# A gated attention block after a GRU: a new order of the head step, and p's low half on VectorE

### Which function is being tuned?

```python
x = x + _L0_cond_ref(cond_2048, x, W_ih, W_hh, b_ih, b_hh)      # GRU, 128 time steps
# the second block, x is [16, 128, 256]
ada = (timestep_embed @ ada_w + ada_b)[:, None, :]
shift1, scale1, gate1, shift2, scale2, gate2 = jnp.split(ada, 6, axis=-1)
x1 = _ln(x) * (1.0 + scale1) + shift1
qkv = (x1 @ qkv_w + qkv_b).reshape(Bc, Tc, 3, H, DH)
q, k, v = (qkv[:, :, 0], qkv[:, :, 1], qkv[:, :, 2])
attn = jnp.einsum('bthd,bshd->bhts', q, k) * DH ** (-0.5)
attn = jax.nn.softmax(attn, axis=-1)
attn_out = jnp.einsum('bhts,bshd->bthd', attn, v).reshape(Bc, Tc, INNER)
attn_out = attn_out @ out_w + out_b
x = x + gate1 * attn_out
x2 = _ln(x) * (1.0 + scale2) + shift2
h = jax.nn.gelu(x2 @ ffn_w1 + ffn_b1, approximate=False)
x = x + gate2 * (h @ ffn_w2 + ffn_b2)
# the outer call: x = x + this block's result
```

### Which lines change?

The order of a head step is new on TensorE (attention product of head d-3 after the key product), on ScalarE and on VectorE (normalization work between the query's low half and the softmax's reciprocal). V's split on GpSimd waits for the negation of the row maximum of the step, and has four buffers. The gate is no longer a ScalarE pass: the bias is added to the residual's input on GpSimd, and VectorE multiplies and adds straight from PSUM, one sequence a step. p's low half is made on VectorE as the last operation of the step. The last two blocks of V are stored by pairs of heads. Left out below are the declarations of buffers and semaphores.

```diff
--- before.py
+++ after.py
@@ -63,9 +63,8 @@
                 place[at] = len(order)
                 at += 1
             order.append((n, pair))
-    order += [(NBL - 2, pair) for pair in range(PAIRS // 2)] + [(NBL - 1, pair) for pair in range(PAIRS // 2)]
-    order += [(NBL - 2, pair) for pair in range(PAIRS // 2, PAIRS)]
-    order += [(NBL - 1, pair) for pair in range(PAIRS // 2, PAIRS)]
+    order += [(NBL - 2, 0), (NBL - 2, 1), (NBL - 1, 0), (NBL - 1, 1)]
+    order += [(n, pair) for pair in range(2, PAIRS) for n in (NBL - 2, NBL - 1)]
     return order, place
 
 
@@ -95,12 +94,12 @@
 
 ROWS_AT, BACK_AT = 13, 17
 
-GATE, RESIDUAL = {4: 0, 6: 1}, {5: 0, 7: 1}
+FIRST, RESIDUAL = {2: 0, 3: 1}, {4: 0, 5: 1, 6: 2, 7: 3}
 FORWARD, BACK, HIGH = {7: 0, 8: 1}, {12: 0, 13: 1}, {14: 0, 15: 1}
 ROW_TILES = {3: (0, 0), 4: (0, 1), 5: (1, 0), 6: (1, 1)}
 STATS, CENTRE, MODULATE = {8: 0, 9: 1}, {11: 0, 12: 1}, {13: 0, 14: 1}
 VAR = 10
-REST, SUM, LOW = {9: 0, 10: 1}, {12: 0, 13: 1}, {0: 0, 1: 1}
+REST, SUM, LOW = {7: 0, 8: 1}, {12: 0, 13: 1}, {0: 0, 1: 1}
 
 SUMS = {4: slice(0, 5), 7: slice(5, BS)}
 MOD_FROM = 3
@@ -147,8 +146,8 @@
         aT_hi = sb("aT_hi", [P, 2, N], f16)
         aT_lo = sb("aT_lo", [P, 2, N], f16)
         v_full = sb("v_full", [P, 2, N])
-        v_hi = sb("v_hi", [P, 3, N], f16)
-        v_lo = sb("v_lo", [P, 3, N], f16)
+        v_hi = sb("v_hi", [P, 4, N], f16)
+        v_lo = sb("v_lo", [P, 4, N], f16)
         mx = sb("mx", [P, QUAD])
         nmx = sb("nmx", [P, QUAD])
         den = sb("den", [P, QUAD])
@@ -361,8 +360,16 @@
             store_values(NBL - 4, 1)
             store_values(NBL - 3, 0)
             store_values(NBL - 3, 1)
-            store_values(NBL - 2, 0)
-            store_values(NBL - 1, 0)
+
+            def store_last(pair):
+
+                scalar, vector = taken(VITEMS.index((NBL - 1, pair)))
+                sp.wait_ge(v_act, scalar)
+                sp.wait_ge(v_dve, vector)
+                side, at = pair // (PAIRS // 2), pair % (PAIRS // 2) * VP
+                for n in (NBL - 2, NBL - 1):
+                    sp.dma_start(v_spill[n * BS:(n + 1) * BS, :, pair * VP:(pair + 1) * VP].rearrange("t b c -> b t c"),
+                                 v_rows[:, n % 2, side, at:at + VP]).then_inc(v_last[pair % 4], 16)
 
             def turn(d):
 
@@ -375,24 +382,32 @@
             def load_values(d):
 
                 g, head = d // H, d % H
+                if d < H:
+                    sp.wait_ge(v_last[head // 2 % 4], 32 * (head // (2 * 4) + 1))
                 if d > 1:
                     sp.wait_ge(v_l, d - 1)
                 sp.dma_start(v_full[:, d % 2, :].rearrange("p (j c) -> p j c", j=QUAD),
                              v_spill[:, g * QUAD:(g + 1) * QUAD, head * DH:(head + 1) * DH]).then_inc(v_in[d % 2], 16)
 
-            for n in (NBL - 2, NBL - 1):
-                sp.wait_ge(v_out[n % 2][0], 16 * (NBL // 2))
+            store_last(0)
+            for n in (NBL - 4, NBL - 3):
+                sp.wait_ge(v_out[n % 2][0], 16 * (NBL // 2 - 1))
             load_values(0)
             load_values(1)
-            for d in range(HEADS):
-                turn(d)
+            store_last(1)
+            store_last(2)
+            turn(0)
+            load_values(2)
+            store_last(3)
+            for d in range(1, HEADS):
                 if d + 2 == H // 2:
-                    for n in (NBL - 2, NBL - 1):
-                        sp.wait_ge(v_out[n % 2][1], 16 * (NBL // 2))
+                    for n in (NBL - 4, NBL - 3):
+                        sp.wait_ge(v_out[n % 2][1], 16 * (NBL // 2 - 1))
                 if d + 2 < HEADS:
                     load_values(d + 2)
-                if 0 < d < 3:
-                    store_values(NBL - 3 + d, 1)
+                turn(d)
+                if d + 3 < PAIRS:
+                    store_last(d + 3)
 
             for g in range(NG - 1):
                 sp.wait_ge(f_out, g * QUAD + QUAD)
@@ -467,10 +482,16 @@
                 quad = slice(g * QUAD, (g + 1) * QUAD)
                 gtt(x2_lo[:, k, quad, :], yf[:, :, k, :], x2_hi[:, k, quad, :], sub).then_inc(ln_lo, 1)
 
+            def bias_first(g, k):
+
+                quad = slice(g * QUAD, (g + 1) * QUAD)
+                gtt(xr_v[:, k, quad, :, :], xr_v[:, k, quad, :, :],
+                    by_block(gbo[:, k, quad].unsqueeze(2).broadcast_to([P, QUAD, T])), add).then_inc(first_ok, 1)
+
             def bias_rest(g, k):
 
                 quad = slice(g * QUAD, (g + 1) * QUAD)
-                pool.wait_ge(o_res, KD * (g + 1))
+                pool.wait_ge(o_res, QUAD * (g + 1))
                 gtt(xr_v[:, k, quad, :, :], xr_v[:, k, quad, :, :],
                     by_block(gb2[:, k, quad].unsqueeze(2).broadcast_to([P, QUAD, T])), add).then_inc(rest_a, 1)
 
@@ -481,27 +502,28 @@
                 gtt(xr_v[:, k, quad, :, :], xr_v[:, k, quad, :, :], by_block(xr2[:, k, quad, :]), add
                     ).then_inc(rest_ok, 1)
 
-            def prob_low(d):
-                pool.wait_ge(p_h, d + 1)
-                gtt(p_lo[:, d % 2, :], flat_prob[d % 2], p_hi[:, d % 2, :], sub).then_inc(p_l, 1)
-
             def value_split(d):
 
                 pool.wait_ge(v_in[d % 2], 16 * (d // 2 + 1))
-                if d > 2:
-                    pool.wait_ge(a_mm, d - 2)
-                nc.gpsimd.tensor_copy(v_hi[:, d % 3, :], v_full[:, d % 2, :]).then_inc(v_h, 1)
+                if d > 3:
+                    pool.wait_ge(a_mm, d - 3)
+                nc.gpsimd.tensor_copy(v_hi[:, d % 4, :], v_full[:, d % 2, :]).then_inc(v_h, 1)
                 pool.wait_ge(v_h, d + 1)
-                gtt(v_lo[:, d % 3, :], v_full[:, d % 2, :], v_hi[:, d % 3, :], sub).then_inc(v_l, 1)
+                gtt(v_lo[:, d % 4, :], v_full[:, d % 2, :], v_hi[:, d % 4, :], sub).then_inc(v_l, 1)
 
             value_split(0)
-            for d in range(HEADS):
+            value_split(1)
+            pool.wait_ge(ada_ok, 4)
+            for d in range(1, HEADS):
                 g, i = d // H, d % H
-                prob_low(d)
                 if d + 1 < HEADS:
+                    pool.wait_ge(s_nm, d + 1)
                     value_split(d + 1)
-                if d >= H and (d + 1) % H == VAR:
-                    norm_rstd(d // H - 1)
+                pool.wait_ge(s_pn, d + 1)
+                if i in FIRST:
+                    bias_first(g, FIRST[i])
+                if g > 0 and i + 1 == VAR:
+                    norm_rstd(g - 1)
                 if g > 0 and i in REST:
                     bias_rest(g - 1, REST[i])
                 if g > 0 and i in SUM:
@@ -719,7 +741,7 @@
 
             def norm_rows(g):
 
-                pe.wait_ge(o_res, KD * (g + 1))
+                pe.wait_ge(o_res, QUAD * (g + 1))
                 pe.wait_ge(ln_y, 2 * g)
                 for j in range(QUAD):
                     for k in range(KD):
@@ -740,9 +762,7 @@
 
             def pair_rows(g, pair):
 
-                pe.wait_ge(o_res, KD * g + pair + 1)
-                if pair == 0:
-                    pe.wait_ge(o_gated, KD * (g + 1))
+                pe.wait_ge(o_res, QUAD * (g + 1))
                 for i in range(2 * KD):
                     mm = nc.tensor.transpose(out_bank(g, pair)[:, i * P:(i + 1) * P],
                                              xr2[:, i % KD, g * QUAD + 2 * pair + i // KD, :], ident[:, :])
@@ -812,7 +832,7 @@
                     pe.wait_ge(a_l, d)
                 for j in range(QUAD):
                     c = slice(j * T, (j + 1) * T)
-                    mm = product(bank[5][:, c], (v_hi[:, d % 3, c], v_lo[:, d % 3, c]),
+                    mm = product(bank[5][:, c], (v_hi[:, d % 4, c], v_lo[:, d % 4, c]),
                                  (pT_hi[:, d % 2, j, :], pT_lo[:, d % 2, j, :]), j == 0, True)
                 mm.then_inc(a_mm, 1)
 
@@ -866,11 +886,11 @@
                 if which == 0:
                     pe.wait_ge(lb_lo, NBL)
                 tall_parts(tall_rest, 0, which, last).then_inc(ready, 1)
+            value_item(VTAIL + 5)
             tall_parts(tall_rest, 1, 1, before)
             tall_parts(tall_rest, 1, 0, last).then_inc(q_mm, 1)
             tall_parts(tall_rest, 1, 1, last).then_inc(k_mm, 1)
-            for i in range(VTAIL + 5, VTAIL + 7):
-                value_item(i)
+            value_item(VTAIL + 6)
             scores(0)
             for i in range(VTAIL + 7, VTAIL + 11):
                 value_item(i)
@@ -884,18 +904,18 @@
             value_item(VTAIL + 14)
             queries(3)
             scores(2)
-            attend(0)
             value_item(VTAIL + 15)
             value_item(VTAIL + 16)
             keys(3)
+            attend(0)
             value_item(VTAIL + 17)
             value_item(VTAIL + 18)
             queries(4)
-            attend(1)
             scores(3)
             for d in range(LAG, HEADS):
                 g, i = d // H, d % H
                 keys(d)
+                attend(d - 3)
```

(79 more changed lines are left out.)

### What does the profiler show before the change?

One profiled execution on the slowest core, in us unless ns is written; L12 is line 12 of the kernel. 1 busy time (PEld: TensorE's weight loads), 2 busy tenths in 40 slices (PEclk: granted clock), 3 DMA queues, 4 the chain that ended last, 5 costly groups with the idle time before them and its releaser, 6 DMA issues.

```text
span 758.5 us, 23585 instructions
## 1 busy us (share of the span) xinstructions
PE 718.8 (95%) x9324; PEld 498.7 (66%) x9324; DVE 532.8 (70%) x1423; ACT 470.0 (62%) x1621; POOL 289.6 (38%) x326
## 2 busy tenths in 40 slices
PE   6899999999999999799999999999999999999997
PEld 5688999899999976455555555555555555544555
DVE  5667666666676676377777889778897888834643
ACT  4445556655655555467667766776667677666453
POOL 0222222222222220554454466555665646520040
PEclk9889999999999999899999999999999999999999
DMA  6221444344433425444343345544433444310001
GB/s 233 94 80 45 128 113 115 101 127 122 119 101 93 110 69 119 120 106 91 98 98 98 84 88 89 92 100 88 91 98 85 93 90 98 87 27 28 29 2 56
DMA packets 116262, 70.17 MB, mean 93 GB/s; under 512 B 72075, under 2 KB 108087, under 8 KB 116151
## 3 DMA queue, kind: packets, MB, share of 16 engines
q1 hardware_dynamic: 115575, 67.09, 36.0%
q10 hardware_dynamic: 576, 1.57, 0.6%
HBM read 32.98 MB, written 18.87 MB: 68 GB/s over the span
## 4 chain that ended last, share of the span: by engine, by line
PE 78%; DVE 12%; ACT 4%; issue 3%; DMA 2%; POOL 0%; SPq 0%; DVEq 0%; ACTq 0%
PE bank L526 18%; PE bank L528 17%; PE bank L527 17%; PE bank L631 11%; PE bank L546 5%; PE bank L639 5%; DVE nmx L1323 3%; ACT prob L1048 2%; DVE mx L1320 2%; DVE prob L1329 1%; DVE four L1339 1%; DVE xn L1314 1%; PE bank L533 1%; DVE h_hi L1250 1%; DMA pT_lo<-p_lo 1%
## 5 line engine op out<-in xcount | busy, mean ns | idle before, releaser
L1048 ACT ACTIVATE prob<-bank,nmx 128x128 f32<-128x128 f32 x256 | 90.5, 368 | 76.9 <-DVE nmx L1323 76.9
L486 POOL TENSOR_TENSOR p_lo<-prob,p_hi 128x512 f16<-128x512 f32 x64 | 74.7, 1168 | 154.2 <-ACT p_hi L1041 150.9
L631 PE MATMUL bank<-h_hi,whh_hi 128*128 128x16 f16 x1536 | 111.6, 174 | 6.9 <-DVE h_hi L1250 6.6
L432 POOL TENSOR_TENSOR w_lo<-stage,w_hi 128x320 f16<-128x320 f32 x64 | 52.1, 814 | 155.4 <-DVE h_lo L1255 152.9
L631 PE MATMUL bank<-h_hi,whh_lo 128*128 128x16 f16 x1536 | 108.8, 172 | 0.4 <-issue 0.4
L631 PEld LDWEIGHTS bank<-h_hi,whh_hi 128*128 128x128 f16 x1536 | 92.7, 97 | 17.3 <-DVE h_hi L1250 16.1
L526 PE MATMUL bank<-y_hi,w_hi 128*128 128x512 f16 x248 | 94.8, 382 | 3.6 <-DVE four L1334 3.4
L527 PE MATMUL bank<-y_hi,w_lo 128*128 128x512 f16 x248 | 94.3, 380 | 0.0
L528 PE MATMUL bank<-y_lo,w_hi 128*128 128x512 f16 x248 | 94.2, 380 | 0.0
L631 PEld LDWEIGHTS bank<-h_hi,whh_lo 128*128 128x128 f16 x1536 | 91.3, 97 | 1.1 <-issue 0.7
L1238 DVE TENSOR_TENSOR_SCAN npre<-zr,bank 128x64 f32<-128x64 f32 x128 | 36.7, 287 | 58.8 <-ACT zr L993 57.3
(11 more groups left out here) (153 smaller groups left out, 2158.4 us busy)
## 6 DMA issues: line engine op xcount, KB each, us to landing
v_spill<-v_rows SPq DMA_DIRECT2D x32, 512.0 KB, 3.9
v_full<-v_spill SPq DMA_DIRECT2D x64, 256.0 KB, 2.9
stage<-in_weights SPq DMA_DIRECT2D x16, 640.0 KB, 4.1
x<-in_x SPq DMA_DIRECT2D x16, 128.0 KB, 4.0
out<-xr SPq DMA_DIRECT2D x3, 512.0 KB, 3.1
xr<-in_ada_r SPq DMA_DIRECT2D x1, 1024.0 KB, 7.7
pT_hi<-p_hi SPq DMA_TRANSPOSE x64, 2.5
pT_lo<-p_lo SPq DMA_TRANSPOSE x64, 2.5
```

The costliest lines, as they stand in the source:

```text
L432: gtt(w_lo[:, j * PC:(j + 1) * PC], stage[:, r % 2, i * PC:(i + 1) * PC], w_hi[:, j * PC:(j + 1) * PC], sub).then_inc(piece_lo, 1)
L486: gtt(p_lo[:, d % 2, :], flat_prob[d % 2], p_hi[:, d % 2, :], sub).then_inc(p_l, 1)
L631: nc.tensor.matmul(out(m0 + m), half[:, k, (m0 + m) * P:(m0 + m + 1) * P], h_hi[:, k * B:(k + 1) * B, 1], start=False, stop=False, skip_gr ...
L1048: op = nc.scalar.activation(prob[:, d % 2, j, :], bank[3][:, j * T:(j + 1) * T], ACT.Exp, bias=nmx[:, j:j + 1], scale=SCALE, accum_out=den ...
```

### How long did it take before?

| | |
|---|---|
| time, median of 3 runs (lowest, highest) | 756.67 us (756.54, 760.99) |
| the profiled execution | 760.32 us, span 758.5 us |
| busy: PE, PEld, DVE, ACT, POOL | 718.8, 498.7, 532.8, 470.0, 289.6 us |
| chain that ended last, by engine | PE 78%, DVE 12%, ACT 4%, issue 3%, DMA 2% |
| row maximum (L1320), mean of one | 688 ns |
| p's low half on GpSimd (L486), mean of one | 1168 ns |
| V's low half on GpSimd (L495), mean of one | 1156 ns |

### What did the forecast say?

The head-step stage was to be bound by VectorE and TensorE together at some 5.35 to 5.45 us a step; savings of 17 us in 48 steps and 2 us in about 12 before them gave 738.0 us, range 731 to 751.

### What happened to the run time?

The kernel now needs 3.8% less time.

The changed kernel takes 728.31 us (median of 4 runs, 727.95 to 729.12) against 756.61 us before (median of 4, 756.16 to 760.99): ratio 0.9615, 95% interval 0.9579 to 0.9651, 28.3 us less. The forecast was 738.0 us, range 731 to 751.

The account below looks back on a forecast made before the run.

Parts of the forecast that it names:

- one cause: Head steps: gaps of about 0.4 us every second step come from nmx taking 1.13 us beside V's split, otherwise 0.17.
- late query low half: Head steps: slow nmx makes the query's low half late for the query product, matching where gaps stand.
- late key low half: Head steps: slow nmx makes the key's low half late for the scores, matching where gaps stand.
- the size of VectorE's cycle: Head steps: with p's low half VectorE's chain takes 5.3 to 5.6 us a step, about as long as TensorE.
- 1 to 2 us a group for variance and modulation: Head steps: each group's variance and modulation adds 1 to 2 us to steps of some 5.35 to 5.45 us.
- 17 us for 48 steps and 2 us for 12: Head steps: 48 with normalization work save about 0.35 us each, the 12 or so before them 0.2 us each.
- More slack for the query's low half: Head steps: attention product ahead of the query product gives the query's low half about 0.7 us more slack.
- normalization in the wait for the exponentials: Head steps: normalization moves into VectorE's wait for the exponentials; no separate size given.
- the residual without its ScalarE pass: Head steps: the residual loses its pass through ScalarE; no separate size given.
- The feared way to the other side: p's low half waits for ScalarE; VectorE's cycle at 6.0 us loses 0.2 us a step, 769 us.

### Why the prediction had the main cause right and the gain too small

**The main cause of the gain: V's split on GpSimd no longer meets the negation of the row maximum (nmx) on VectorE.** The prediction read the gaps of about 0.4 us in every second step as one cause, nmx taking 1.13 instead of 0.17 us beside V's split. That was right. With nothing but the split held until nmx is done, the kernel before took 734.60 us instead of 757.72, which is 23.1 us. With GpSimd's waits for nmx and for the normalized p taken out of the changed kernel, it took 755.96 us instead of 728.31. The meeting itself, in the kernel before:

```profile
...
501.00 0.17 DVE L1323 TENSOR_SCALAR nmx<-mx 128x4 f32<-128x4 f32 x1
...
501.17 1.16 POOL L495 TENSOR_TENSOR v_lo<-v_full,v_hi 128x512 f16<-128x512 f32 x1
...
505.48 0.61 POOL L493 CAST v_hi<-v_full 128x512 f16<-128x512 f32 x1
...
506.17 1.16 POOL L495 TENSOR_TENSOR v_lo<-v_full,v_hi 128x512 f16<-128x512 f32 x1
...
506.22 1.13 DVE L1323 TENSOR_SCALAR nmx<-mx 128x4 f32<-128x4 f32 x1
...
```

In the first step nmx starts 0.17 us ahead of V's low half and takes 0.17 us. In the second it starts 0.05 us behind it, and ends at 507.35 where V's low half ends at 507.33. The whole trace of the kernel before says the same: 34 of its 64 negations took over 0.2 us, each of them ended 0.02 to 0.03 us behind an operation of GpSimd, and for 33 of them that was V's low half. The Trainium skill, "SBUF — State Buffer", SBUF: two separate sides, says that VectorE and GpSimd share a pair of ports that is locked for a whole instruction, by a VectorE operation in a two-port mode or with two SBUF inputs, and that the other blocks. The ends 0.02 to 0.03 us apart agree with it.

**How 1 us on VectorE becomes 0.7 us on TensorE.** From the end of nmx two ways lead to the scores: over the query's low half and TensorE's query and attention products, and over the exponentials, the normalized p and the key's low half. The prediction had the late query low half delay the query product, and the late key low half delay the scores. The trace of the kernel before bears out both. In the step with the late nmx above, L1334 is the query's low half, L1339 the key's, y_hi the query product and the last row the scores:

```profile
...
507.27 0.74 DVE L1334 SCALAR_TENSOR_TENSOR four<-bank,small,four 128x512 f16<-128x512 f32 x1
...
508.06 0.10 PEld L526 LDWEIGHTS bank<-y_hi,w_hi 128*128 128x128 f16 x1 [0.51 <-DVE four L1334]
...
509.75 0.74 DVE L1339 SCALAR_TENSOR_TENSOR four<-bank,small,four 128x512 f16<-128x512 f32 x1
...
510.59 0.22 PE L526 MATMUL bank<-four 128*128 128x128 f16 x1 [0.39 <-issue]
...
```

Between 330 and 620 us TensorE paused by 0.1 us or more ahead of the scores 31 times, and each time the scores began 0.10 to 0.11 us after the key's low half had ended, though the rows name only "issue". By the starts of its matmuls TensorE lost 0.18 us before the query product and 0.55 us before the scores of such a step; with the plain step behind it that made 11.19 us, where two plain steps make 10.46. With nothing but the split held no wait for the query's low half is left in this stretch.

**The step that failed first: the size of VectorE's cycle.** The prediction added up VectorE's operations with p's low half to 5.3 to 5.6 us a step, said that VectorE and TensorE would bind together at 5.35 to 5.45 us, and charged 1 to 2 us a group for variance and modulation. Measured were 5.23 us in plain steps (ten steps from 341.56 to 393.89) and 86.0 and 85.8 us for the 16 steps of a group with normalization work, 5.37 a step. TensorE's own products nearly fill that: 18 matmuls of 512 columns with starts 0.2155 us apart and 24 of 128 columns at 0.0556 us make 5.21 us, and with 16 transposes a group, 0.11 us each, 16 steps make 85.2 us. The Trainium skill, "TensorE: Matmul & The Clock Gate", Wait — 56ns, not 53.3ns?, gives start-to-start times of 215.7 and 55.6 ns for these two shapes at full clock; the trace agrees. The term that was too long is VectorE's four operations behind the reciprocal: they were priced at their durations, 0.66 to 0.74 us, and start 0.60 to 0.66 us apart. Normalization work fits into VectorE's wait for the exponentials. In the traces the 44 steps from head 19 on gained 19.5 us and the 16 before them 4.2, where 17 us for 48 steps and 2 us for 12 were forecast: 4.7 us of the miss.

**The step that failed second, and the larger one: what happens at the head of the stage.** The prediction gave nothing, and no reason, for the new order of V's last projections and their storing by pairs. In the kernel before, V of head 0 came back so late that GpSimd, which had V's split ahead of p's low half in its queue, held the first attention product up by 6.1 us, and TensorE then ran at a granted clock of 0.50 to 0.57 for 5.8 us. With this order and the storing by pairs alone the kernel took 750.13 us instead of 757.72, 7.6 us of gain that the sum did not have. The two terms, 7.6 and 4.7 us, less 1.5 us lost at the end of the kernel, make 10.8 us by single traces; the time lay 9.7 us below the forecast. The hole stood in the trace of before: the row maxima of heads 2 and 3 start at 302.33 and 318.31 us, 16 us apart, where the next ones are 5.3 us apart.

**The steps that were credited and are worth nothing.** More slack for the query's low half, normalization in the wait for the exponentials, and the residual without its ScalarE pass were named as gains. With only V's split held and V's last blocks stored by pairs, in the kernel before, the time was 727.55 us (ratio 0.9605, interval 0.9584 to 0.9625), as good as the whole change (0.9615, interval 0.9579 to 0.9651). Between 330 and 620 us TensorE was busy 289.4 of 290 us there, so next to nothing was left to win in the steps. The new arrangement loses some 1.5 us at the end of the kernel (96.8 instead of 95.3 us from the last row maximum); it loses them as well with p's low half back on GpSimd (96.8) and with the two waits taken out (97.0), so that neither of these does it; which part does stays open.

**The feared way to the other side did not come.** p's low half on VectorE waits for nothing: idle time before it is 0.0 us in 39 steps. With it back on GpSimd the changed kernel took 727.23 us. So its place makes no difference as long as the split is held. When the split was not held, the changed kernel was 5.8 us slower than the old order with V stored by pairs (755.96 against 750.13 us), and p's low half had a mean of 943 instead of 676 ns: on VectorE it is one more operation that GpSimd's work can stretch.

### What carries over to other kernels?

When a small VectorE operation has two durations in the trace (0.17 and 1.1 us here), look at what GpSimd runs at that moment before reordering anything: one wait on GpSimd, which had the time to spare, gave 23.1 us here, where the whole change gave 28.3. Price what a change does where a stage begins as well as in its steady steps; a list of the starts of one operation that comes once a step shows such a hole at a glance. Once TensorE's products filled the step here, moving work between the other engines was worth nothing: look first for gaps on the engine that sets the pace.

### What was unexpected of the hardware?

- A negation of 128x4 elements (nmx) was stretched from 0.17 to 1.13 us by a GpSimd subtraction that began 0.05 us ahead of it. In the step before, it began 0.17 us ahead of the same subtraction and kept its 0.17 us.
- VectorE's operations with both inputs in SBUF were stretched as well, by another rule: in the changed kernel without GpSimd's two waits all 35 stretched p_lo ended 0.54 to 0.55 us behind the GpSimd operation that they met, where nmx ended 0.02 to 0.03 us behind it. By these figures an operation of 0.69 us that begins in the last 0.14 us of GpSimd's loses nothing (an estimate, 0.69 less 0.55), and prob lost nothing at 487.75 us, 0.13 us before V's low half ended. In the kernel before, prob took up to 1.04 us beside GpSimd's normalization work.
- The block goes both ways: in the same run without the waits V's low half, begun at 335.04 us, took 1.71 instead of 1.16 us while p_lo ran its usual 0.68 us from 335.05 us on.
- After a wait of 6.1 us TensorE's granted clock was 0.50 for the next 3.8 us, and 0.57 for 2.0 us more, which by the estimate of 2.8 us adds nearly half again to what the wait itself costs.
